# A selective-scan layer: the turned activations kept in memory and fetched by DMA, and the column sums written in y's own order

**Profiler page.** How to read it: one execution, slowest core, us unless ns; L and a number is a source line. 1 busy time by engine, 2 the same in 40 slices (tenths; PEclk the granted TensorE clock), 3 DMA queues, 4 the chain that set the end, 5 groups by cost and what they waited for, 6 DMA issues and landing times.

```text
span 1337.8 us, 44004 instructions; the slowest of 8 cores (1315.4 to 1337.8 us)
## 1 busy us (share of the span) xinstructions
PE 1224.8 (92%) x19096; PEld 878.6 (66%) x19096; DVE 805.6 (60%) x1392; ACT 645.4 (48%) x1494; POOL 426.3 (32%) x661
## 2 busy tenths in 40 slices
PE   4999999989989988889999999999899999898897
PEld 4887853456558755558997878534555586555587
DVE  4422249958864479965353122499587654799554
ACT  2544314446654457745125443145466544576451
POOL 5000000017666237765000000000166660576640
PEclk9999999989999989999659999999899999899999
DMA  6000000000000010040010000000100000100001
GB/s 112 2 1 1 1 0 1 0 19 11 4 3 2 3 25 4 4 73 2 13 37 1 1 1 2 1 0 0 26 4 4 3 3 2 26 4 4 2 3 48
DMA packets 33310, 15.25 MB, mean 11 GB/s; under 512 B 32288, under 2 KB 32864, under 8 KB 32992
## 3 DMA queue, kind: packets, MB, share of 16 engines
q1 hardware_dynamic: 31776, 12.14, 4.6%
q10 hardware_dynamic: 1344, 0.30, 0.1%
HBM read 6.10 MB, written 3.15 MB: 7 GB/s over the span
## 4 chain that ended last, share of the span: by engine, by line
PE 80%; DVE 11%; issue 4%; ACT 2%; DMA 1%; ACTq 1%; DVEq 0%; PEldq 0%
PE bank L982 9%; PE bank L710 7%; PE bank L698 7%; PE bank L925 7%; PE bank L890 6%; PE bank L869 5%; PE bank L911 5%; PE bank L965 5%; PE bank L758 4%; DVE arena L1486 4%; PE bank L787 4%; PE bank L1004 4%; PE bank L720 2%; PE bank L546 2%; PE bank L814 2%
## 5 line engine op out<-in xcount | busy, mean ns | idle before, releaser
L1309 POOL TENSOR_TENSOR arena<-arena 128x96 f32<-128x96 f32 x256 | 127.4, 516 | 362.7 <-ACTq L351 362.7
L390 POOL TENSOR_TENSOR arena<-arena 128x384 f32<-128x384 f32 x128 | 145.2, 1134 | 111.2 <-ACT arena L1212 96.4
L1608 DVE TENSOR_TENSOR r<-a,tri 128x768 f16<-128x768 f16 x256 | 166.0, 649 | 1.1 <-PE bank L890 0.9
L1309 POOL TENSOR_TENSOR arena<-ecum,arena 128x96 f32<-128x96 f32 x256 | 135.3, 560 | 85.5 <-PE bank L965 70.9
L890 PE MATMUL bank<-r,after 128*128 128x384 f16 x512 | 127.2, 329 | 14.2 <-DVE arena L390 10.5
L1128 ACT ACTIVATE arena<-arena 96x256 f32<-96x256 f32 x256 | 136.7, 536 | 0.5
L1080 ACT ACTIVATE arena<-bank,bias 128x384 f32<-128x384 f32 x144 | 83.7, 581 | 102.9 <-PE bank L698 99.4
L1465 DVE COPY arena<-bank 96x384 f32<-96x384 f32 x48 | 39.3, 818 | 152.7 <-PE bank L710 152.5
L1486 DVE SCALAR_TENSOR_TENSOR arena<-arena,wconv 96x1024 f32<-96x1024 f32 x88 | 112.2, 1280 | 23.0 <-ACT arena L1106 20.5
L982 PE MATMUL bank<-arena 32*32 32x128 f32 x3072 | 125.3, 271 | 0.0
L1657 DVE TENSOR_TENSOR arena<-arena,bank 96x512 f32<-96x512 f32 x64 | 63.9, 998 | 98.8 <-PE bank L982 98.6
(11 more groups left out here) (167 smaller groups left out, 2035.4 us busy)
## 6 DMA issues: line engine op xcount, KB each, us to landing
arena<-dec SPq DMA_DIRECT2D x4, 780.0 KB, 7.2
arena<-in_x SPq DMA_DIRECT2D x2, 1536.0 KB, 12.2
out<-arena SPq DMA_DIRECT2D x8, 384.0 KB, 2.9
arena<-in_x SPq DMA_DIRECT2D x2, 768.0 KB, 16.5
cst<-in_consts SPq DMA_DIRECT2D x1, 483.0 KB, 4.4
wbc<-in_wbc SPq DMA_DIRECT2D x1, 192.0 KB, 3.3
arena<-in_W2T ACTq DMA_DIRECT2D x1, 144.0 KB, 4.8
arena<-in_W ACTq DMA_DIRECT2D x1, 144.0 KB, 13.6
```

The costliest lines, as they stand in the source:

```text
L390: return eng.tensor_tensor(mk[:, c % WRING].rearrange("p (r t) -> p r t", r=R), decays, gm3[:, c, :].unsqueeze(1).broadcast_to((128, R, Q) ...
L1309: return tt(own_rows(c), rc(weight)[:, c, :].rearrange("p (g r) -> p g r", g=HALF).unsqueeze(3).broadcast_to((128, HALF, RH, N)), tok3[:, ...
L1608: v.tensor_tensor(r16[:, c % 2].rearrange("p k (t r) -> p k t r", r=R), a16[:, :, R * c:R * c + R].unsqueeze(2).broadcast_to((128, 2, Q, R ...
```

**Old kernel.**

| | us |
|---|---|
| median of 3 runs | 1327.27 |
| lowest, highest | 1325.48, 1327.67 |
| the profiled execution, its own time | 1339.81 |
| its span, slowest core (core 0) | 1337.8 |
| spans of the other cores | 1315.4 to 1324.5 |
| TensorE busy, core 0 | 1224.8 (92%) |
| VectorE busy | 805.6 (60%) |
| ScalarE busy | 645.4 (48%) |
| GpSimd busy | 426.3 (32%) |
| mean granted TensorE clock, core 0 | 0.955 |

**Computes.**

```python
xi = silu(depthwise_conv3x3(gn(x) @ w_in) + b_conv)           # (B, 64, 64, 192)
xs = cross_scan(xi)        # 4 orders: rows, columns, and both reversed; L = 4096 tokens
x_dbl = einsum("blkd,kcd->blkc", xs, x_proj_weight)           # dt (6 heads), B (16), C (16)
dt = softplus(dts + dt_bias); decay = exp(dt * As)
h  = decay * h + (dt * u) B^T ;  y = h C                      # per step, 6 heads of 32, state 16
ys = ys + us * Ds
y  = cross_merge(ys)       # back to (h, w) order, the four orders summed
out = x + layernorm(y) @ w_out
```

**Patch.** In the row order `u` is turned once for two chunks (a pair, 128 tokens) without the double copy, ScalarE keeps the turned pair in SBUF (`utp`), SyncE stores it to a DRAM tensor (`u_tokens`) and copies it by four DMAs onto both halves of the partitions (`ut`, a ring of four pairs, sent three pairs ahead). In the column order nothing is turned: a DMA fetches two columns at a time from the DRAM tensor. VectorE multiplies out of SBUF rather than PSUM. In the column pass TensorE makes one product of 128 columns with constant operands for each chunk (`fill`). The additions of the column sums run in y's own order, the bank read across. After the last carry TensorE makes two constant products of 512 columns while it waits for the last addition.

```diff
+UPAIRS = 4
+AHEAD = 3
+FILLCOL = 128
-            return y4[:, :, cs, :] if o == 0 else y4[:, :, :, cs].rearrange("p g h w -> p g w h")
+            return y4[:, :, cs, :] if o == 0 else y4[:, :, :, cs]
+        def y_sums(o, q):
+            return y_bank(q) if o == 0 else y_bank(q).rearrange("p g c t -> p g t c")
...
+            def ut_free(img, o, p):
+                if p >= UPAIRS:
+                    sp.wait_ge(up_ready, img * (2 * NC) + o * NC + 2 * (p - UPAIRS) + 2)
+            def send_row_pair(img, p):
+                sp.wait_ge(ut_kept, img * NP + p + 1)
+                sp.dma_start(utok[img, 2 * Q * p:2 * Q * (p + 1), :], utp[:, p % UPAIRS, :]).then_inc(ut_stored[p % UPAIRS], 16)
+                ut_free(img, 0, p)
+                for k in range(2):
+                    for d in range(2):
+                        sp.dma_start(ut[Q * d:Q * d + Q, p % UPAIRS, k * DI:(k + 1) * DI],
+                                     utp[Q * k:Q * k + Q, p % UPAIRS, :]).then_inc(ut_in[p % UPAIRS], 16)
+            def fetch_column_pair(img, p):
+                if p == 0:
+                    sp.wait_ge(g_ready, (img + 1) * (2 * NC // CB))
+                    for k in range(UPAIRS):
+                        sp.wait_ge(ut_stored[k], pair_stored(img, NP - UPAIRS + k))
+                ut_free(img, 1, p)
+                src = utok[img].rearrange("(h w) n -> h w n", h=H)[:, 2 * p:2 * p + 2, :].rearrange("h w n -> h (w n)")
+                sp.dma_start(ut[:, p % UPAIRS, :], src.unsqueeze(0).broadcast_to((2, H, 2 * DI))).then_inc(ut_in[p % UPAIRS], 16)
             for img in range(images):
-                for o in range(2):
-                    lay_forward_decays(img * 2 + o)
+                for p in range(AHEAD):
+                    send_row_pair(img, p)
+                lay_forward_decays(img * 2)
+                for p in range(AHEAD, NP):
+                    send_row_pair(img, p)
+                for p in range(UPAIRS):
+                    fetch_column_pair(img, p)
+                lay_forward_decays(img * 2 + 1)
+                for p in range(UPAIRS, NP):
+                    fetch_column_pair(img, p)
...
+                    def turn_pair(p):
+                        if p >= 2:
+                            pe.wait_ge(ut_kept, img * NP + p - 1)
+                        apart(pe)
+                        for g in range(HALF):
+                            i = nc.tensor.transpose(bank[p % 2][:, g * C:(g + 1) * C],
+                                                    u4[:, g, 2 * p:2 * p + 2, :].rearrange("p a b -> p (a b)"), ident(C))
+                        i.then_inc(ut_ready, 1)
-                    def turn_u(c):
-                        pe.wait_ge(uc_ready, n0 + (c + 1))
-                        reuse(pe, up_ready, n0, c, 2)
...
                     def turn_u_later(c):
-                        if c >= 2:
-                            turn_u(c)
+                        p, k = divmod(c, 2)
+                        if o == 0 and k == 0 and p + AHEAD < NP:
+                            turn_pair(p + AHEAD)
+                    def fill(c):
+                        if o == 1:
+                            warm(1, c % 2, FILLCOL)
-                    skewed([(0, turn_u_later), (0, log_decay), (-2, add_state), (-3, inner)])
+                    skewed([(0, turn_u_later), (0, fill), (0, log_decay), (-2, add_state), (-3, inner)])
...
+                pe.wait_ge(ch_ready, (img + 1) * 2 * NP)
+                warm(2, 0)
                 pe.wait_ge(carry_added, (img + 1) * 2 * NQ)
-                pe.wait_ge(ch_ready, (img + 1) * 2 * NP)
...
-                    def copy_u_twice(c):
-                        reuse(act, ut_ready, n0, c, 4)
-                        ac(ud[0:C, c % 4], chunk(u4, o, c).unsqueeze(2).broadcast_to((C, HALF, 2, Q)),
-                           ACT.Copy).then_inc(uc_ready, 1)
+                    def keep_pair(p):
+                        act.wait_ge(ut_ready, img * NP + p + 1)
+                        if p >= UPAIRS:
+                            act.wait_ge(ut_stored[p % UPAIRS], pair_stored(img, p - UPAIRS))
+                            act.wait_ge(ut_in[p % UPAIRS], row_pair_in(img, p - UPAIRS))
+                        ac(utp[:, p % UPAIRS, :], bank[p % 2][:, 0:DI], ACT.Copy).then_inc(ut_kept, 1)
...
                     def scale_u(c):
-                        dve.wait_ge(ut_ready, n0 + (c + 1))
+                        p, k = divmod(c, 2)
+                        if k == 0:
+                            dve.wait_ge(ut_in[p % UPAIRS], row_pair_in(img, p) if o == 0 else column_pair_in(img, p))
                         reuse(dve, inner_ready, n0, c, 4)
                         v.tensor_tensor(up[:, c % 4].rearrange("p (r d) -> p r d", r=R),
-                                        bank[c % 2][:, 0:R * DH].rearrange("p (r d) -> p r d", r=R),
+                                        ut[:, p % UPAIRS, k * DI:(k + 1) * DI].rearrange("p (r d) -> p r d", r=R),
...
-                            v.tensor_tensor(y_chunks(o, q), y_chunks(o, q), y_bank(q), ALU.add).then_inc(inner_kept, 1)
+                            v.tensor_tensor(y_chunks(o, q), y_chunks(o, q), y_sums(o, q), ALU.add).then_inc(inner_kept, 1)
...
-                            v.tensor_tensor(y_chunks(o, q), y_chunks(o, q), y_bank(q), ALU.add).then_inc(carry_added, 1)
+                            v.tensor_tensor(y_chunks(o, q), y_chunks(o, q), y_sums(o, q), ALU.add).then_inc(carry_added, 1)
```

More of the change, by code:

```diff
@@ L157, in build @@
         dec = sb("dec", 2 * SLOT)
+        utok = nc.dram_tensor("u_tokens", (images, L, DI), F32, kind="Internal").ap()
         xT = sb("xT", L)
@@ L200, in build @@
         state_at = at[0]
-        bct = take(2 * 4 * CB * Q).rearrange("p (k g t) -> p k g t", k=2, g=4)
+        bct_flat = take(2 * 4 * CB * Q)
+        bct = bct_flat.rearrange("p (k g t) -> p k g t", k=2, g=4)
+        ut = bct_flat[:, 0:2 * UPAIRS * DI].rearrange("p (s n) -> p s n", s=UPAIRS)
         st = take(2 * NST)
@@ L208, in build @@
         ring_at0 = at[0]
-        ud = take(4 * HALF * 2 * Q, ring_at0).rearrange("p (s g k t) -> p s g k t", s=4, g=HALF, k=2)
+        utp = take(UPAIRS * DI, ring_at0).rearrange("p (s n) -> p s n", s=UPAIRS)
         up = take(4 * R * DH).rearrange("p (s n) -> p s n", s=4)
@@ L278, in y_chunks, with row_pair_in, column_pair_in, pair_stored @@
             cs = slice(YB * q, YB * (q + 1))
-            return y4[:, :, cs, :] if o == 0 else y4[:, :, :, cs].rearrange("p g h w -> p g w h")
+            return y4[:, :, cs, :] if o == 0 else y4[:, :, :, cs]
         def y_bank(q):
             return bank[6 + q % 2][0:C, :].rearrange("p (g c t) -> p g c t", g=HALF, c=YB)
+        def y_sums(o, q):
+            return y_bank(q) if o == 0 else y_bank(q).rearrange("p g c t -> p g t c")
+        def row_pair_in(img, p):
+            return img * (5 * 16 * NP // UPAIRS) + 64 * (p // UPAIRS + 1)
+        def column_pair_in(img, p):
+            return img * (5 * 16 * NP // UPAIRS) + 64 * NP // UPAIRS + 16 * (p // UPAIRS + 1)
+        def pair_stored(img, p):
+            return img * (16 * NP // UPAIRS) + 16 * (p // UPAIRS + 1)
         w2_in = sem("w2_in")
@@ L317, in build @@
         decf_laid, decb_laid = sem("decf_laid"), sem("decb_laid")
-        uc_ready = sem("uc_ready")
+        ut_kept = sem("ut_kept")
+        ut_in = [sem(f"ut_in{k}") for k in range(UPAIRS)]
+        ut_stored = [sem(f"ut_stored{k}") for k in range(UPAIRS)]
         tok_ready, tok_out, tok_dve = sem("tok_ready"), sem("tok_out"), sem("tok_dve")
@@ L541, in _, with warm @@
             mm = nc.tensor.matmul
-            def warm(n, b=7, cols=512):
+            def warm(n, b=7, cols=512, at=0):
                 for _ in range(n):
-                    mm(bank[b][:, 0:cols], K["after"], cst[:, 0:cols], start=True, stop=True)
+                    mm(bank[b][:, at:at + cols], K["after"], cst[:, 0:cols], start=True, stop=True, skip_group_check=True)
             ph = Phase(pe)
@@ L842, in _ @@
                             cb(o, b)
+                        for p in range(2):
+                            turn_pair(p)
                         sums()
+                        turn_pair(2)
+                        pe.wait_ge(ut_kept, img * NP + 2)
                     else:
@@ L858, in _ @@
                         sums()
-                    warm(1, 0)
+                    warm(1, 1)
                     ph.end()
-                    def turn_u(c):
-                        pe.wait_ge(uc_ready, n0 + (c + 1))
-                        reuse(pe, up_ready, n0, c, 2)
[L867 to L873, removed]
-                        turn_u(c)
                     def turn_u_later(c):
-                        if c >= 2:
-                            turn_u(c)
+                        p, k = divmod(c, 2)
+                        if o == 0 and k == 0 and p + AHEAD < NP:
+                            turn_pair(p + AHEAD)
                     def log_decay(c):
```

(18 more changed lines are left out.)

**Effect.** The kernel now needs 8.2% more time.

| | before | after |
|---|---|---|
| median, us | 1326.66 (4 runs) | 1434.77 (4 runs) |
| lowest, highest | 1325.48, 1327.67 | 1434.3, 1437.72 |
| span of the profiled execution, slowest core | 1337.8 | 1435.9 |
| spans of all cores | 1315.4 to 1337.8 | 1422.3 to 1435.9 |
| mean granted TensorE clock, range over the cores | 0.955 to 0.972 | 0.918 to 0.938 |

The ratio after to before is 1.082, with a 95% interval of 1.0801 to 1.0839: the kernel is slower by 108 us, where a gain of 27 was forecast.

The account below looks back on a forecast made before the run. TensorE was taken to set both passes, VectorE close behind in the column one. Gains of 8 us a row pass and 7 a column pass, for two images 30, were cut to 27: 1300 us, 1283 to 1322 in 8 cases of 10.

Parts of the forecast that it names:

- four DMAs a pair and the store must run beside it; I take 2 us back: Row pass: DMAs run alongside; 2 us off the 10 us gain for the fourth pair queueing behind the forward decays; net 8.
- The strongest way to the other side: Row pass: keeping, store, four copies and multiply at 10 us a loop outlast three pairs ahead; 106 us, kernel 1335 us.
- all slower outcomes together: Whole kernel: slower than before by over 0.2%, chance 0.11.
- The constant product costs about 0.22 us: Column pass, TensorE: a 128-column product costs about 0.22 us against 0.32 us of turns removed; gain 0.10 a chunk, 6 us.
- VectorE shouldn't hold TensorE back: Column pass: cheaper additions save VectorE 0.15 us a chunk, so it gives way; 1 to 2 us more from shorter waits.
- the forecast's 1.29 us a chunk: Column pass: VectorE's busy time a chunk before the change, taken as what has to give way.
- Turning a pair costs TensorE what a chunk's turn did: Row pass, TensorE: half of a chunk's 0.32 us of turns goes, 64 x 0.16 = 10 us.
- The additions of the column sums: Column pass, VectorE: an addition to y falls from 1302 to 684 ns, once in four chunks, 0.15 us a chunk.
- the 81 us that the forecast comes to: Row pass: its length after the forecast net gain of 8 us, taken from the measured 89.3 us.

**Why the prediction was wrong.**

**The main cause** is that the two DMA transports that feed VectorE are slower than the passes they feed. With the column fetch alone rewritten as two DMAs of 64 rows the kernel fell from 1434.8 to 1373.3 us; with the row pair's four copies alone made two (which leaves out half of the turned data, but moves as many bytes) it fell to 1395.0; with both it came to 1332.6. So 102 of the 108 us that were lost are these two, in parts of 61 and 40 that add up.

**The step that failed first: "four DMAs a pair and the store must run beside it; I take 2 us back".** It took the DMAs as free, and priced only the queueing behind the decays at a row pass's start. What bound was neither bytes nor landing but SyncE: an issue takes 0.57 to 0.59 us, five of them 2.99 us a pair at best, where TensorE took 2.8 us a pair in the kernel before. With stalls between them the pass took 113.8 instead of 89.3 us, and SyncE's DMA instructions lasted 106 us of a stretch of 116. With three issues and the same bytes it took 93.9 us; with five issues and half the bytes in the copies 112.6. No row that the forecast rested on held the price of an issue.

**The column fetch wasn't priced at all.** The column pass was taken to have no transport worth a term; it became the larger loss, 126.8 instead of 93.7 us. The fetch is one DMA of 192 KB whose pattern begins with a broadcast dimension of 2. Split at just that dimension into two DMAs, with the same rows, stride and bytes, it landed in 2.6 us instead of 11 to 14, and the pass took 94.4 us. The share of the DMA engines was only 0.17 while the fetch was what everybody waited for: in the trace two of its packets of 1536 bytes, rarely three, were under way at a time, 2.06 on average, and the fetches queued behind each other at about 4 us apiece. The Trainium skill, "DMA: Bandwidth & Descriptors", in the section on why a DMA increments its semaphore by 16, says how many engines one DMA is dealt to: the largest number up to 16 that divides the outermost dimension that isn't 1 of both patterns. By that the fetch with its 2 ran on 2 engines and each half with 64 rows on 16. The trace agrees: each fetch had two packets under way and its semaphore rose twice on landing, while a half had up to 16 packets and more under way and its semaphore rose 16 times.

**The strongest way to the other side was named, and all slower outcomes together were given 0.11.** It said that the loop of keeping, store, four copies and multiplying would pace the row pass at 3.3 us a pair, 106 us, and end the kernel at 1335. The row pass did become that slow, at 113.8 / 32 = 3.6 us a pair. The mechanism was near the right one (the loop's latency was named, and the issuing inside it binds), but its price stood on no row, and it was weighed as remote for want of one. Its sum also took the row pass before as the 95 us of the stretch that it had read; the pass was 89.3 us, so that 106 us would have cost 33 us for two images and not 22.

**"The constant product costs about 0.22 us" was mis-sized.** This is the product of 128 columns that TensorE makes for each chunk of the column pass. Its price was scaled down from a product of 512 columns (0.89 us) by the columns. Products of 128 columns took 0.42 us each on the chain, both at a granted clock of 1.00. The turns that went took 0.32, so the exchange costs TensorE 0.10 us a chunk instead of giving 0.10; over 64 chunks that is 13 us a column pass between forecast and chip, on TensorE's side. No run took the product away, so what it cost the kernel is not shown.

**"VectorE shouldn't hold TensorE back" failed too.** The sum gave the operand's move from PSUM to SBUF no term. In the kernel before with only that operand moved (none of the DMAs, and u left out of the product), the multiplication by dt took 487 ns instead of 352 on average and the spreading of the decays 755 instead of 649, on one core of each; the column pass took 106.2 us instead of 93.7, and the kernel was slower by a ratio of 1.0235. The single multiplications ranged up to 1156 ns where they had never passed 373 on any core. All 238 of over 800 ns began under a GpSimd instruction and ended 0.21 to 0.22 us after it, and of the 508 with no GpSimd tensor instruction beside them none took more than 364 ns. VectorE had also less room than the forecast's 1.29 us a chunk: that divided the busy time of a stretch of 90 us by 64 chunks, where the pass lasts 93.7 us and VectorE was busy for 86.76 of 93, about 1.36 us a chunk. The Trainium skill, "SBUF — State Buffer", in the section on who interferes with whom, says that a VectorE instruction with two SBUF inputs contends with a GpSimd instruction that reads SBUF, and one with at most one such input, outside the 2-port modes, doesn't. The trace agrees: dt was in SBUF already, so moving the other operand made the second input, and the mean went up by 135 ns, all of it in instructions with GpSimd beside them.

**What held.** Turning a pair costs TensorE what a chunk's turn did (0.32 us on the chain in both). The additions of the column sums fell from 1302 ns to 677 as forecast. In the kernel before this alone made the column pass 2.4 us shorter and the kernel 8 us faster (ratio 0.994). The Trainium skill, "SBUF — State Buffer", in the note on cachelines in the section on the DMA port swizzle, says that accesses one after another to the same 16-byte line run at full bandwidth and that each crossing to a new line costs. The trace agrees: four float32 columns in order (16 bytes), instead of one every 256 bytes, halve the addition. ScalarE was busy for 82 us less without its double copies; it stood for only 2% of the chain before, so no gain was expected of that, but no run tested it alone.

**Why the gain isn't there with both transports rewritten.** 1332.6 us was measured and 1300 forecast. In the column pass VectorE is the reason: its additions take 9 us less, but the multiplication by dt and the spreading of the decays take 8 us more each, so that it is busy for 92.94 of 94 us (86.76 of 93 before) and the pass ends where it began (94.3 against 93.7). In the row pass, where half of the turns did go, VectorE is busy for 84.25 us instead of 71.12, so the 81 us that the forecast comes to (89.3 less 8) could not be had. The pass is in fact 6 us longer than before (95.2 against 89.3). The SBUF operand alone, with all the turns still there, explains 1.7 of these (91.0). The rest stays open; SyncE's three issues a pair still show stalls there, and no run took the store away. Nor was a kernel tried in which another engine issues half of the copies.

The lower granted clock (0.84 and 0.89 in the passes, 0.98 before) was no cause of its own: with both transports rewritten it read 0.95 and 1.00 without any other edit.

**What to carry to other kernels.**

Before data is moved from an engine to DMAs inside a tight loop, count the issues of a period against the issuing engine (here 0.6 us each), and look at the outermost dimension of each pattern: a DMA that everybody waits for at a low DMA share may run on few engines, and here two DMAs with an outermost dimension of 64 were in flight for a fifth of the time. An operand that moves from PSUM to SBUF can make its instruction collide with GpSimd (352 to 487 ns on average here); look at the spread of its durations, not only at the shortest. And price a small constant product by a row of its own size, not by its columns.

**What the runs showed of the hardware.**

- A DMA issue on SyncE mostly took 0.57 to 0.59 us, for 64 or 128 rows of 768 bytes alike, now and then 0.9 to 2.3 us without a wait that the profile shows. The 192 KB fetch took 1.03 us at least.
- 192 KB in rows of 1536 bytes: 11 to 14 us in flight as one DMA with an outermost dimension of 2 (several queued, two packets under way at a time, 66 ns each, about 4 us a fetch), 2.6 us as two of 64 rows.
- A float32 multiplication of 128x192 on VectorE: 335 to 373 ns with one operand in PSUM, 337 to 1156 ns with both in SBUF beside a busy GpSimd (at most 364 ns where no GpSimd tensor instruction overlapped it), and its neighbour with two SBUF operands slowed as well (649 to 755 ns on average).
- An addition of 96x512 in float32 on VectorE: 1302 ns with the SBUF side at a stride of 256 bytes, 677 ns in runs of 16 bytes with the PSUM side at a stride instead.
- Constant float32 products at a granted clock of 1.00: 0.89 us for 512 columns, 0.42 us for 128.
